# Bias products in the two halves of the array, the first map's bias added by DVE, and DVE's low parts ahead of the next one-hots

**Trace summary.** One profiled execution on the slowest core, in us unless ns is written; L12 is line 12 of the kernel. 1 busy time (PEld: TensorE's weight loads), 2 busy tenths in 40 slices (PEclk: granted clock), 3 DMA queues, 4 the chain that ended last, 5 costly groups with the idle time before them and its releaser, 6 DMA issues.

```text
span 2223.3 us, 20360 instructions
## 1 busy us (share of the span) xinstructions
PE 2068.6 (93%) x7057; PEld 1185.8 (53%) x7057; DVE 811.0 (36%) x1539; ACT 572.0 (26%) x1064; POOL 815.5 (37%) x845
## 2 busy tenths in 40 slices
PE   6688888889999999999999999989998899999995
PEld 2355555554455444455544455548883345556674
DVE  8606666668200141000030000156512415535554
ACT  0154444441000041000060000162012533534452
POOL 0373777777777777777772000000000000000000
PEclk9889999999999999999999999989999999999997
DMA  8015656778555414445405444137940000000000
GB/s 259 11 40 185 210 183 216 276 264 326 160 134 160 155 29 124 147 148 159 146 2 152 145 148 159 45 116 241 328 158 0 0 0 5 5 10 7 8 10 16
DMA packets 108586, 271.79 MB, mean 122 GB/s; under 512 B 45759, under 2 KB 72847, under 8 KB 103108
## 3 DMA queue, kind: packets, MB, share of 16 engines
q1 hardware_dynamic: 67636, 189.66, 27.0%
q10 hardware_dynamic: 14224, 80.33, 9.4%
q0 software_dynamic: 26624, 0.48, 0.9%
HBM read 186.68 MB, written 83.70 MB: 122 GB/s over the span
## 4 chain that ended last, share of the span: by engine, by line
PE 87%; DVE 7%; issue 4%; ACT 1%; DVEq 1%; DMA 0%; ACTq 0%; SPq 0%
PE bank L1471 36%; PE bank L1559 15%; PE bank L1510 6%; PE bank L1439 6%; PE bank L1362 5%; PE bank L1547 4%; PE bank L1580 4%; PE bank L1348 3%; DVE emb L641 2%; PE bank L1270 2%; PE bank L1344 1%; PE bank L1311 1%; PE bank L1419 1%; PE bank L1312 1%; PE bank L1335 1%
## 5 line engine op out<-in xcount | busy, mean ns | idle before, releaser
L1471 PE MATMUL bank<-ring,h_nm 128*128 128x512 f32 (+2 forms) x2100 | 798.8, 539 | 3.6 <-PE bank L1471 1.5
L1471 PEld LDWEIGHTS bank<-ring,h_nm 128*128 128x128 f32 x2100 | 394.3, 190 | 373.2 <-issue 199.8
L462 POOL DMA_INDIRECT A_d<-wS,idxA x416 | 414.5, 996 | 239.8 <-issue 125.0
L462 POOL DMA_INDIRECT C_d<-cnt,idxC x416 | 398.3, 957 | 127.9 <-issue 126.5
L1559 PE MATMUL bank<-za,w 128*128 128x512 f32 (+2 forms) x896 | 341.3, 543 | 12.2 <-ACT za L1216 12.2
L1559 PEld LDWEIGHTS bank<-za,w 128*128 128x128 f32 x896 | 171.2, 192 | 180.3 <-issue 133.7
L1362 PE MATMUL bank<-emb,hot 128*128 128x512 f32 x416 | 121.7, 414 | 41.1 <-issue 30.9
L1077 ACT ACTIVATE emb<-bank 128x512 fp32r<-128x512 f32 x208 | 113.0, 595 | 133.5 <-PE bank L1348 133.5
L1154 ACT COPY PT<-bank 128x512 f32<-128x512 f32 (+2 forms) x28 | 14.9, 531 | 511.2 <-PE bank L1471 511.2
L773 DVE BATCH_NORM_STATS2 bst<-HT 128x6 f32<-128x512 f32 (+2 forms) x42 | 26.3, 626 | 329.0 <-ACT HT L1117 329.0
L634 DVE TENSOR_TENSOR hot<-iota,relT 128x512 fp32r<-128x512 f32 x104 | 72.0, 693 | 172.5 <-PE bank L1362 106.4
(11 more groups left out here) (193 smaller groups left out, 1909.1 us busy)
## 6 DMA issues: line engine op xcount, KB each, us to landing
ring<-A_d SPq DMA_DIRECT2D x75, 795.0 KB, 4.3
ring<-A_d SPq DMA_DIRECT2D x75, 768.0 KB, 4.3
C_d<-zt ACTq DMA_DIRECT2D x25, 1564.0 KB
ring<-C_d SPq DMA_DIRECT2D x25, 795.0 KB, 4.4
ring<-C_d SPq DMA_DIRECT2D x25, 768.0 KB, 4.3
chunk<-in_edge_attr SPq DMA_DIRECT2D x103, 128.0 KB
A_d<-wS,idxA POOLq DMA_INDIRECT x416
C_d<-cnt,idxC POOLq DMA_INDIRECT x416
```

The source lines that it names most:

```text
L462: pool.indirect_dma_start(dram[:, :], bass.IndirectOffsetOnAxis(ap=idx[:, j:j + 1], axis=0), values[:, j:j + 1], None).then_inc(S[f"{name} ...
L1471: ins = pe.matmul(bank[q][:, 0:w], h_nm[:, k, m * P:m * P + P], ring[:, n_ % NSLOT, at:at + w], start=opens, stop=closes)
```

**Starting point.**

| what | before |
|---|---|
| time, median of 3 (lowest to highest) | 2225.82 us (2224.70 to 2226.44) |
| the profiled execution's own time | 2225.07 us |
| its span | 2223.3 us |
| PE, DVE, ACT, POOL busy | 93%, 36%, 26%, 37% |
| PE busy in the first map, 96 to 148 us | 48.39 of 52.00 us |
| one block of the first map, from its transposes to the next ones' | 1.86 us |
| PE, DVE, ACT busy in the edge groups, 157 to 517 us | 318.28, 243.93, 150.97 of 360.00 us |
| granted clock and share of the DMA engines in that stretch | 0.99 and 0.66 |
| the same from 480 to 517 us | 1.00 and 0.86 |
| last start of a scatter into `A_d` | 657.2 us |
| PE busy from 517 to 850 us | 327.20 of 333.00 us |

**Computes.**

```python
h = jnp.maximum(_layernorm(x, axis=-1), 0.0)
h = h @ W_in + b_in                    # the first map: 3125 x 256
...
# the second network's edges, made early in the kernel:
e = jax.nn.relu(ea @ ee_w1 + ee_b1)    # 53125 x 64 times 64 x 256
e = e @ ee_w2 + ee_b2
agg = jax.ops.segment_sum(x[src] + e, dst, num_segments=n)
```

**Patch.** The row `one_row` and its product are gone; `b_in` is loaded to all 128 partitions and DVE adds it while it moves the block to `h_nm`. The bias of the edge map, as a high row and a low row, is laid out twice, in rows 0 and 32 and in rows 64 and 96, and the product into each bank of a pair takes 64 of the rows. DVE makes the low parts of group q before the one-hots of group q+1.

```diff
--- before.py
+++ after.py
@@ -230,8 +230,7 @@
         ident = own("ident", [P, P])
         identR = put("identR", [NR, NR], hg_at, F32R)
         pairs = put("pairs", [NGR, NGR], hg_at + 4096)
-        b_in = own("b_in", [1, D])
-        one_row = own("one_row", [1, P])
+        b_in = own("b_in", [P, D])
         r_eb2 = own("r_eb2", [P, D])
         COLS = [(f"L0_gnn_{n}", L) for n in ("b1", "g1", "be1", "b2", "g_out", "b_out")] + \
                [("L1_gnn_ee_b1", 1), ("L1_gnn_ee_b2", 1)]
@@ -339,7 +338,7 @@
                          ).then_inc(S["x_in"], 16)
             sp.dma_start(x_nm[0:LASTR, NB - 1, :], t["x"][(NB - 1) * P:N, :]).then_inc(S["x_in"], 16)
             sp.dma_start(W_in[:, :, :], dram_T(t["L0_gnn_W_in"], DH)).then_inc(S["win_in"], 16)
-            sp.dma_start(b_in[:, :], t["L0_gnn_b_in"].rearrange("(a n) -> a n", a=1)).then_inc(S["win_in"], 16)
+            sp.dma_start(b_in[:, :], t["L0_gnn_b_in"].partition_broadcast(P)).then_inc(S["win_in"], 16)
             for h in range(2):
                 sp.dma_start(ee1[h * EA:h * EA + EA, :], t["L1_gnn_ee_w1"]).then_inc(S["w_in"], 16)
             sp.dma_start(b1_row[:, :], t["L1_gnn_ee_b1"].rearrange("(a n) -> a n", a=1)).then_inc(S["b1_in"], 16)
...
@@ -514,9 +512,9 @@
             c(dve.memset(chunk[:, :, :, :], 0.0))
             c(dve.memset(ee1b[:, :].bitcast(F32), 0.0))
             c(dve.memset(two_rows[:, :].bitcast(F32), 0.0))
-            c(dve.memset(two_rows[0:1, :].bitcast(F32), 1.0))
-            c(dve.memset(two_rows[32:33, :].bitcast(F32), 1.0))
-            dve.wait_ge(S["consts"], 9)
+            for r in range(4):
+                c(dve.memset(two_rows[32 * r:32 * r + 1, :].bitcast(F32), 1.0))
+            dve.wait_ge(S["consts"], 8)
             c(dve.tensor_copy(identR[:, :], ident[0:NR, 0:NR]))
 
             c(dve.tensor_copy(pairs[:, :].rearrange("p (g h) -> p g h", h=2),
@@ -545,12 +543,14 @@
                 c(dve.tensor_scalar(relQ[:, :], dstF[:, :], first[:, 0:1], None, ALU.subtract))
 
                 dve.wait_ge(S["b1_in"], 16)
-                c(dve.tensor_copy(ee1b[0:1, 0:D], b1_row[:, :]))
-                c(dve.tensor_copy(ee1b[0:1, D:2 * D], b1_row[:, :]))
-                for h in range(2):
-                    c(dve.tensor_tensor(ee1b[32:33, h * D:h * D + D], b1_row[:, :], ee1b[0:1, h * D:h * D + D].bitcast(F32),
-                                        ALU.subtract))
-                dve.wait_ge(S["consts"], 9)
+                for r in (0, 64):
+                    for h in range(2):
+                        c(dve.tensor_copy(ee1b[r:r + 1, h * D:h * D + D], b1_row[:, :]))
+                for r in (0, 64):
+                    for h in range(2):
+                        c(dve.tensor_tensor(ee1b[32 + r:33 + r, h * D:h * D + D], b1_row[:, :],
+                                            ee1b[0:1, 0:D].bitcast(F32), ALU.subtract))
+                dve.wait_ge(S["consts"], 8)
                 c(dve.scalar_tensor_tensor(tmpQ[:, :], dstF[:, :], float(SHARE), eQ[:, :], ALU.mult, ALU.subtract))
                 c(dve.tensor_reduce(bad[0:NGR, 3:4], tmpQ[:, :], AX.X, ALU.max))
                 c(dve.tensor_reduce(place[:, :], tmpQ[:, :], AX.X, ALU.min))
@@ -626,6 +626,11 @@
             c(dve.reciprocal(rs[:, :], sd[:, :]))
             dve.scalar_tensor_tensor(nb[:, :], mv[:, :, 0], -1.0, rs[:, :], ALU.mult, ALU.mult).then_inc(S["ln_nb"], 1)
 
+            dve.wait_ge(S["win_in"], 32)
+            for b in range(NB):
+                dve.wait_ge(S["w_mm"], b + 1)
+                dve.tensor_tensor(h_nm[:, b, :], bank[2 + b % 2][:, 0:D], b_in[:, :], ALU.add).then_inc(S["win_done"], 1)
+
             def edges(ps_):
                 dve.wait_ge(S["s_init"], 1 + 2 * DH)
 
@@ -671,9 +676,9 @@
                     before = None if head else offsets(i - 1)[3]
                     offs = offsets(i)
                     for q in range(8):
+                        low_parts(i * 8 + q, q % 2)
                         if not tail or q < 7:
                             one_hots(i * 8 + q + 1, (q + 1) % 2)
-                        low_parts(i * 8 + q, q % 2)
                         if head and q < 2:
                             continue
                         u = i * 4 + q // 2 - 1
...
@@ -1043,17 +1048,13 @@
 
             first_norm(0)
             first_norm(1)
-            for b in range(NB + 1):
+            for b in range(NB):
                 if b + 2 < NB:
                     first_norm(b + 2)
-                if b < NB:
-                    act.wait_ge(S["w_mm"], max(b - 2, 0))
-                    act.wait_ge(S["tr_mm"], b + 1)
-                    act.copy(hT[:, b % 3, :, :], bank[b % 2][:, 0:D].rearrange("p (m n) -> p m n", m=DH)
-                             ).then_inc(S["h0T"], 1)
-                if b:
-                    act.wait_ge(S["w_mm"], b)
-                    act.copy(h_nm[:, b - 1, :], bank[2 + (b - 1) % 2][:, 0:D]).then_inc(S["win_done"], 1)
+                act.wait_ge(S["w_mm"], max(b - 2, 0))
+                act.wait_ge(S["tr_mm"], b + 1)
+                act.copy(hT[:, b % 3, :, :], bank[b % 2][:, 0:D].rearrange("p (m n) -> p m n", m=DH)
+                         ).then_inc(S["h0T"], 1)
 
             def own_edges():
 
...
@@ -1308,9 +1309,9 @@
                 if b >= 2:
                     pe.wait_ge(S["win_done"], b - 1)
                 for kk in range(DH):
-                    pe.matmul(bank[2 + b % 2][:, 0:D], hT[:, b % 3, kk, :], W_in[:, kk, :], start=kk == 0, stop=False)
-                pe.matmul(bank[2 + b % 2][:, 0:D], one_row[:, :], b_in[:, :], start=False, stop=True
-                          ).then_inc(S["w_mm"], 1)
+                    ins = pe.matmul(bank[2 + b % 2][:, 0:D], hT[:, b % 3, kk, :], W_in[:, kk, :], start=kk == 0,
+                                    stop=kk == DH - 1)
+                ins.then_inc(S["w_mm"], 1)
 
             pe.wait_ge(S["win_in"], 32)
             for b in range(NB + 1):
@@ -1340,9 +1341,10 @@
                     pe.wait_ge(S["e_aT"], 1 + ps_ * NGR + g + 1)
                     pe.wait_ge(S["e_lo"], (ps_ * NGR + g) * 2 + 2)
                     pair = bank[2 + 2 * (g % 2):4 + 2 * (g % 2)]
-                    for bk in pair:
-                        pe.matmul(bk[:, :], two_rows[:, :], ee1b[:, :], start=True, stop=False)
-
+
+                    for h in range(2):
+                        pe.matmul(pair[h][:, :], two_rows[h * EA:h * EA + EA, :], ee1b[h * EA:h * EA + EA, :],
+                                  start=True, stop=False)
                     for r in range(2):
                         for h in range(2):
                             ins = pe.matmul(pair[h][:, r * D:r * D + D], aT[h * EA:h * EA + EA, g % 2, r, :],
```

More of the change, by code:

```diff
@@ L448, in _ @@
             c(pool.memset(onesf[:, :], 1.0))
-            c(pool.memset(one_row[:, :], 1.0))
             c(pool.iota(eQ[:, :], [[1, GE]], base=0, channel_multiplier=GE, allow_small_or_imprecise_dtypes=True))
@@ L1012, in _ @@
             load_edges(act, t["src"], sH)
-            act.wait_ge(S["consts"], 9)
+            act.wait_ge(S["consts"], 8)
             def clear_rows(b):
@@ L1259, in _ @@
             pe.sem_inc(S["ring_free"], NSLOT)
-            pe.wait_ge(S["consts"], 9)
+            pe.wait_ge(S["consts"], 8)
             def add_equal(i0, i1):
```

**Effect.** The kernel now needs 2.7% less time.

| what | before | after |
|---|---|---|
| time, median | 2225.82 us (2224.70 to 2226.44; 2226.13 us with a fourth execution of 2264.80 us, left out here) | 2165.80 us (2164.64 to 2166.96) |
| ratio after to before, with its 95% interval | | 0.9728 (0.9714 to 0.9741) |
| span of the profiled execution | 2223.3 us | 2164.2 us |
| first map: first product with `W_in` to first bias product of the edges | 98.4 to 156.3 us | 100.5 to 137.6 us |
| edge stage: from there to the first product of the aggregation | 156.3 to 518.2 us, 361.9 us | 137.6 to 461.9 us, 324.3 us |

The span is 59.1 us shorter: the map stage gives 20.8 us (57.9 to 37.1), it starts 2.1 us later, the edge stage gives 37.6 us, and the rest of the program is 2.8 us shorter.

What follows compares the result with a forecast made beforehand. The prediction took PE, or a chain through PE and DVE, to set the end where the change acts, with time won carrying through. It summed 15 + 41 + 21 - 6 = 71 us, hence 2155 us, range 2138 to 2184 us.

Steps and rivals of the forecast that it cites:

- The first map: First map: PE sets the pace; dropping the bias product wins about 0.6 us in each of 25 blocks, 15 us.
- The order on DVE: Edge groups: low parts ahead of the one-hots should remove nearly all of PE's 41 us of gaps before the sums.
- a circle of sum, one-hots, low parts and next sum: Edge groups: the sum frees `hot`, then one-hots 0.69 us, low parts 1.28 us, next sum 1.17 us; period about 3.46 us.
- The halves: Edge groups: bias products on half the rows run in pairs, saving about 0.2 us per group, 21 us in all.
- Given back: Losses of 6 us: about 1 us extra DVE writes at the start, about 5 us denser DMA load and `A_d` scatters.

**Why the prediction was right in its range, and which terms were off.**

The change made the kernel faster by 60.0 us, from 2225.8 to 2165.8 us, and 2155 us was forecast (2138 to 2184 us). There are two main causes. In the edge groups DVE no longer stands between one sum and the next: with only the order on DVE changed, that stage fell from 361.9 to 332.2 us, 29.7 us less. And the first map lost its bias product: with only the first map changed the kernel took 2205.6 us, about 21 us less (ratio to before 0.9903, interval 0.9883 to 0.9922). The bias products in halves of the array gave the smallest part, 7.9 us of the edge stage. The mechanism of each gain was foretold, but none of the sizes was met. The first map gave 5.8 us more than forecast and nothing of the 6 us was given back on the whole, while the order and the halves gave 24 us less; that the total is only 11 us off is partly luck.

**The first map, 15 us forecast, 20.8 us measured in its stage.** The step took the 0.62 us of the bias product out of each block's 1.86 us and left 1.24 us. Measured are 1.08 us, 0.78 us less, which is 19.5 us for 25 blocks. The missed 0.16 us lie around the one-row product: from the start of a block's products to what follows them it is 0.87 us instead of 0.96 us, and from the transposes to the products 0.21 instead of 0.27 us.

**The order on DVE, 41 us forecast, 29.7 us measured.** The step called a circle of sum, one-hots, low parts and next sum the period of the edge groups, and said that nearly all 41.1 us of PE's idle time ahead of the sums would go with it. The circle did set the period: with the order alone changed PE's pace went from 3.32 to 2.99 us per group. The step that failed is that it gave all 41.1 us to the circle. Its period of about 3.46 us is the average over the stage, turns of DVE's loop included. The sums of the kernel before, in the timeline (the last number is the idle time before them), show the difference between groups inside a turn and the one behind it:

```profile
404.39 1.18 PE L1362 MATMUL bank<-emb,hot 128*128 128x512 f32 x4 [0.38 <-issue]
407.74 1.17 PE L1362 MATMUL bank<-emb,hot 128*128 128x512 f32 x4 [0.20 <-DVE emb L641]
411.90 1.17 PE L1362 MATMUL bank<-emb,hot 128*128 128x512 f32 x4 [1.24 <-issue]
```

Groups inside a turn come every 3.30 or 3.35 us with 0.38 or 0.20 us of idle time, the group behind a turn after 4.16 us with 1.24 us. The 12 turns hold 16.6 us of the 41.1 us (0.96 to 2.34 us each), the groups between them about 24 us. With the order alone changed the 24 us went, and 13.0 us stayed at the turns. There DVE's queue branches back, loads offsets from SBUF into registers twice and computes addresses, and in the changed kernel DVE does nothing for up to 3.8 us. With the loop written out the kernel took 2153.4 us, and with one of the two loads saved as well the idle time ahead of the sums fell to 1.0 us and the time to 2141.3 us, 24.5 us below the changed kernel: so much was left at the turns and in what they delay.

**The halves, 21 us forecast, 7.9 us measured.** The step said that bias products on half of the rows run in pairs and save 0.2 us per group. Once DVE is out of the circle they do: 0.33 us from their start to the map's instead of 0.63 us, and the pace falls from 2.99 to 2.75 us per group, 24 us over 104 groups. The Trainium skill, in "TensorE: Matmul & The Clock Gate", section "Part 3: Packing small matmuls — row/col tiling", says that products in different row groups of the array run concurrently; the trace agrees by these 0.33 us for two. But the stage shrank only from 332.2 to 324.3 us, because the step left out what else PE then waits for. PE's idle time ahead of the sums grew from 14.2 to 23.9 us. 3.6 us were lost to attributes that landed 14 us after their issue on DMA engines 0.91 busy. And three groups ran at the lower clock instead of one, behind waits of PE of 2.70, 2.13 and 3.6 us; the granted clock there was 0.50 or 0.51, while another stop of 2.68 us left it at 1.00. The two more groups cost about 3 us, an estimate from the distances between the sums (4.29 us behind the stop of 2.13 us where 3.03 us are usual, 7.89 us at the late attributes where 2.64 us and the wait of 3.6 us make 6.24 us). Why the stops at the turns grew is only in part known: moving the writes that clear `C_d` behind the edges took 4.0 us off them, the rest fits a faster PE that leaves DVE less slack, which was not isolated. That the halves depend on the order is shown: with them alone in the kernel before, the edge stage took 362.7 us, as long as before, and PE's idle time grew from 41.1 to 65.8 us instead.

**Given back, 6 us forecast.** The step set 5 us aside for the DMA load at the end of the edges and the scatters into `A_d`. 1 us was allowed for the extra one-row writes that DVE makes at the start, and the map began 2.1 us later (first product at 100.5 for 98.4 us). In the five kernels with these writes the first product stood at 100.1 to 101.7 us, in the three without them at 97.9 to 99.4 us. That the denser DMA load would cost a few us near the end of the edges was right, by the 3.6 us wait and what hangs on it, which are counted in the 7.9 us above. The scatters into `A_d` cost nothing: their last start moved from 657.2 to 634.9 us, and from the first product of the aggregation to the end the program took 1702.3 us, before 1705.1 us. With the writes that clear `C_d` moved behind the edges the wait for attributes went and the stage took 8.3 us less. But ACT may not evict before all these writes have landed, PE waited 61.7 us for one bank, and 56 us were lost in all.

**What to carry to other kernels.**

When two engines take turns, work out the circle first: while it is the longer one, savings on PE alone buy nothing; taking the other engine out of it pays, and makes the rest pay. Before a sum of idle time is promised as a gain, look at where its pieces lie: here 16.6 of 41.1 us lay at the turns of a loop, which the change did not touch, and they were 22.8 us after it. In this map the product with one row occupied PE for 0.62 us of a block, and each of the two products with 128 rows for 0.48 us, so a bias belongs to an engine that is idle there.

**What the runs showed of the hardware.**

Four offsets loaded from SBUF into DVE's registers took 0.34 to 1.22 us, and most of the register operations behind them 0.18 us each, ahead of DVE's next work; with two such loads and a loop's branch DVE stood still for up to 3.8 us. The loads of the last five turns took 0.55 to 0.94 us in the changed kernel and 0.34 to 0.35 us with the writes that clear `C_d` moved away, but also 0.34 to 0.35 us in the kernel before with these writes in place. What makes a load slow is open.

The granted clock of the first map differed between executions with the same load. Before the map PE idled 14.0 us in every kernel here, and the granted clock of 80 to 98 us was 0.50 to 0.63. In the profile before it was 0.89 in the map's first 12 us and 1.00 after them. With the halves alone, whose first map has the same products, it stayed at 0.50 until the map's end, although PE was busy for all of the 75 us from 110 to 185 us, and the edges began 41 us later. That the other long executions have the same cause is concluded from their time and mean clock, as only this one was profiled. In the five kernels without the bias product in the map none of the 21 executions is longer in this way; in the five profiled ones the map ran at 1.00 from 110 to 124 us. Why a stream of the same products is granted full clock in one execution and half in the next is open, and so is what in the changed map helps.
